# Attention in a fused layer: new values placed by SyncE, gathers ahead of them on GpSimd, a semaphore per gathered tile, and output stores moved around the key loads

### What is the reference?

```python
# B=64, S=32, D=128, HQ=32, HK=8; PAGES=64 of PSIZE=32 rows, NPP=16 pages a sequence, L=512
kc = k_cache[block_table].reshape(bsz, L, HK, D)
vc = v_cache[block_table].reshape(bsz, L, HK, D)
k_all = jnp.concatenate([kc, k], axis=1)          # 512 cached keys and 32 new ones
v_all = jnp.concatenate([vc, v], axis=1)
valid_c = jnp.arange(L)[None, :] < cache_seqlens[:, None]
scores = jnp.einsum('bqhd,bkhd->bhqk', q, k_all) * SCALE      # k_all, v_all repeated HQ // HK = 4 times
scores = jnp.where(valid[:, None, None, :], scores, -1e+30)
probs = jax.nn.softmax(scores, axis=-1)
o = jnp.einsum('bhqk,bkhd->bqhd', probs, v_all)
```

### Which lines change?

New values: SyncE puts them straight into `v` with four transfers a sequence, one for each head of a half, in place of two into `v_new` and four copies by GpSimd; they are loaded one sequence ahead, not two, and SyncE waits until the sequence before has been worked up. Gathers: GpSimd issues them once the mask is made, without the copies before them; each of the four tiles has its own semaphore, GpSimd waits for the gather of two sequences ago where it waited for the last one, and TensorE waits tile by tile. Stores: the store of half 0 of the sequence before stands ahead of the key loads, that of half 1 at the end as it did. At the start SyncE also waits for the clearing of the fifth tile.

```diff
             def load_new_v(b, par):
-                wait(sp, v_new_placed, HALF_HEADS * (b - 1))
-                for half in range(HALVES):
-                    src = scratch["v"][bass.ds(SEQ * b, SEQ), HALF * half:HALF * half + HALF]
-                    sp.dma_start(v_new[:, par, half, :], src.rearrange("s (h d) -> h s d", h=HALF_HEADS))\
-                      .then_inc(v_new_loaded[par], 16)
-            def store(b):
-                for half in range(HALVES):
-                    heads = slice(HALF_HEADS * REP * half, HALF_HEADS * REP * (half + 1))
-                    sp.wait_ge(oT_ready, HALVES * b + half + 1)
-                    sp.dma_start(scratch["o"][bass.ds(b, 1), :, heads, :].rearrange("o d h s -> d (o h s)"),
-                                 oT[:, half, :]).then_inc(o_stored[half], 16)
+                wait(sp, group_done, HALVES * (b - 1))
+                src = scratch["v"][bass.ds(SEQ * b, SEQ), :].rearrange("s (f h d) -> h s f d", f=HALVES, h=HALF_HEADS)
+                for h in range(HALF_HEADS):
+                    rows = slice(SEQ * h, SEQ * h + SEQ)
+                    sp.dma_start(v[rows, par, GATHERS, :].rearrange("s (f c) -> s f c", f=HALVES)
+                                 [:, :, D * h:D * h + D], src[h]).then_inc(v_new_loaded[par], 16)
+            def store(b, half):
+                heads = slice(HALF_HEADS * REP * half, HALF_HEADS * REP * (half + 1))
+                sp.wait_ge(oT_ready, HALVES * b + half + 1)
+                sp.dma_start(scratch["o"][bass.ds(b, 1), :, heads, :].rearrange("o d h s -> d (o h s)"),
+                             oT[:, half, :]).then_inc(o_stored[half], 16)
             def sequence(b, par, source, cache_part=None):
+                if not is_number(b, 0):
+                    store(b - 1, 0)
                 if not is_number(b, 0, BATCH - 1):
                     load_keys(b + 1, 1 - par, par, source)
                 if par == 1 and not is_number(b, BATCH - 1):
                     fetch_pages(b + 2)
-                if not is_number(b, 0, BATCH - 2, BATCH - 1):
-                    load_new_v(b + 2, par)
+                if not is_number(b, 0, BATCH - 1):
+                    load_new_v(b + 1, 1 - par)
...
                 if not is_number(b, 0):
-                    store(b - 1)
+                    store(b - 1, 1)
+            sp.wait_ge(zeroed, 1)
             for b in range(2):
...
-            load_new_v(2, 0)
...
-            store(BATCH - 1)
+            for half in range(HALVES):
+                store(BATCH - 1, half)
...
             def gather(i, par):
-                wait(pool, v_loaded[1 - par], 16 * GATHERS * (i + par))
+                for j in range(GATHERS):
+                    wait(pool, v_loaded[par][j], 16 * i)
...
-                wait_all(pool, pool_passed, (mask_ready, b + 1), (group_done, HALVES * (b - 1)),
-                         (v_new_loaded[par], 16 * HALVES * (i + 1)))
-                for h in range(HALF_HEADS):
-                    rows = slice(SEQ * h, SEQ * h + SEQ)
-                    pool.tensor_copy(v[rows, par, GATHERS, :].rearrange("s (f c) -> s f c", f=HALVES)
-                                     [:, :, D * h:D * h + D], v_new[rows, par, :, :]).then_inc(v_new_placed, 1)
-                wait_all(pool, pool_passed, (v_new_placed, HALF_HEADS * (b + 1)))
+                wait_all(pool, pool_passed, (mask_ready, b + 1), (group_done, HALVES * (b - 1)))
                 for j in range(GATHERS):
                     pool.indirect_dma_start(
...
-                        .then_inc(v_loaded[par], 16)
+                        .then_inc(v_loaded[par][j], 16)
...
-                if n % HK == 0:
-                    pe.wait_ge(v_loaded[b_par], 16 * GATHERS * (i + n // PAIR + 1))
-                    pe.wait_ge(v_new_placed, HALF_HEADS * (2 * i + n // HK + 1))
...
                 for j in range(GATHERS):
+                    if n % HK == 0:
+                        pe.wait_ge(v_loaded[b_par][j], 16 * (i + 1))
...
                 pe.wait_ge(probsT_new_ready, group + 1)
+                if half == 0 and 0 in heads:
+                    pe.wait_ge(v_new_loaded[b_par], 16 * HALF_HEADS * (i + 1))
```

More of the change, by code:

```diff
@@ L486, in attend @@
         v = sb("v", [P, 2, KEY_TILES, HK * D])
-        v_new = sb("v_new", [P, 2, HALVES, D])
         key_pos = sb("key_pos", [P, KEYS])
@@ L511, in attend @@
         kq_loaded = [sem("kq_loaded0"), sem("kq_loaded1")]
-        v_loaded = [sem("v_loaded0"), sem("v_loaded1")]
+        v_loaded = [[sem(f"v_loaded{par}_{j}") for j in range(GATHERS)] for par in range(2)]
         v_new_loaded = [sem("v_new_loaded0"), sem("v_new_loaded1")]
-        v_new_placed = sem("v_new_placed")
         o_stored = [sem("o_stored0"), sem("o_stored1")]
```

### What did one profiled run look like?

One profiled execution on the slowest core, in us unless ns is written; L12 is line 12 of the kernel. 1 busy time (PEld: TensorE's weight loads), 2 busy tenths in 40 slices (PEclk: granted clock), 3 DMA queues, 4 the chain that ended last, 5 costly groups with the idle time before them and its releaser, 6 DMA issues. The chain is left out here.

```text
span 2539.4 us, 56665 instructions
## 1 busy us (share of the span) xinstructions
PE 2409.6 (95%) x15904; PEld 2126.6 (84%) x15904; DVE 1839.6 (72%) x3953; ACT 1645.6 (65%) x4298; POOL 1378.9 (54%) x1482
## 2 busy tenths in 40 slices
PE   8999999999499999999999999999997999999998
PEld 7777777777399999999999999999996677777776
DVE  4499999999488888989899989989886422222222
ACT  4466666666487888888888888988886422222221
POOL 0399999999434445444444444444443444444443
PEclk9999999999799999999999999999998999999999
DMA  5233333333688887788888888887885533323331
GB/s 190 99 96 96 96 109 96 95 96 95 229 290 296 281 299 267 265 300 284 273 294 287 286 276 279 306 274 268 299 286 180 172 94 99 101 90 103 96 97 61
DMA packets 418708, 495.40 MB, mean 195 GB/s; under 512 B 35986, under 2 KB 339138, under 8 KB 416068
## 3 DMA queue, kind: packets, MB, share of 16 engines
q1 hardware_dynamic: 372868, 347.19, 42.2%
q0 software_dynamic: 45760, 147.31, 16.7%
HBM read 290.94 MB, written 88.08 MB: 149 GB/s over the span
## 5 line engine op out<-in xcount | busy, mean ns | idle before, releaser
L846 PE MATMUL banks<-a_probsT,a_v 128*128 128x128 f32 x4096 | 545.6, 276 | 32.8 <-DMA a_v<-in_v_rows,a_vrow_now 29.2
L846 PEld LDWEIGHTS banks<-a_probsT,a_v 128*128 128x128 f32 x4096 | 499.1, 192 | 40.6 <-issue 38.2
L748 DVE TENSOR_TENSOR a_kqlo<-a_kqraw,a_kqhi 128x672 fp32r<-128x672 f32 x512 | 438.3, 856 | 37.2 <-ACT a_kqhi L686 37.0
L758 DVE CUSTOM_DVE_ANT_0 a_scores<-banks,a_mask 128x544 f32<-128x544 f32 x512 | 368.2, 719 | 118.5 <-PE banks L807 97.6
L686 ACT CAST a_kqhi<-a_kqraw 128x672 fp32r<-128x672 f32 x512 | 382.2, 747 | 24.5 <-DMA a_kqraw<-in_k_cacheT 24.5
L702 ACT COPY a_probsT<-banks 128x512 f32<-128x512 f32 x512 | 301.6, 589 | 145.5 <-PE banks L821 144.4
L695 ACT ACTIVATE a_probs<-a_scores,a_nmax 128x544 f32<-128x544 f32 x512 | 387.6, 757 | 6.2 <-DVE a_nmax L758 3.4
L805 PE MATMUL banks<-a_kqhi 128*128 128x272 f32 x1024 | 339.2, 331 | 30.3 <-DVE a_kqlo L748 30.3
L1056 POOL DMA_INDIRECT f_down<-in_down,f_down_now x192 | 216.5, 1128 | 246.2 <-PE banks L1237 200.8
L668 POOL DMA_INDIRECT a_v<-in_v_rows,a_vrow_now x256 | 271.8, 1062 | 113.5 <-issue 61.4
L441 PE MATMUL banks<-p_wh,p_xh 128*128 128x512 f32 x768 | 315.0, 410 | 8.8 <-DVE p_wl L343 7.7
(11 more groups left out here) (125 smaller groups left out, 5020.4 us busy)
## 6 DMA issues: line engine op xcount, KB each, us to landing
a_kqraw<-a_kcache SPq DMA_DIRECT2D x880, 128.0 KB, 5.7
q_scratch<-p_rot_out SPq DMA_DIRECT2D x128, 256.0 KB, 2.3
a_kqraw<-q_scratch SPq DMA_DIRECT2D x64, 512.0 KB, 7.6
o_scratch<-a_oT SPq DMA_DIRECT2D x128, 256.0 KB
f_o_raw<-o_scratch SPq DMA_DIRECT2D x128, 256.0 KB, 2.8
a_kqraw<-in_k_cacheT SPq DMA_DIRECT2D x144, 128.0 KB, 4.9
p_wraw<-in_w_all SPq DMA_DIRECT2D x12, 1024.0 KB, 5.3
v_scratch<-p_vout SPq DMA_DIRECT2D x32, 256.0 KB, 2.0
```

What stands on the lines that cost most here:

```text
L748: dve.tensor_tensor(kqlo[:, n % RING, :].rearrange("d (j s) -> d j s", s=PSIZE), kqraw[:, par, :, n % HK, :], kqhi[:, n % RING, :].bitcast ...
L758: dve.tensor_tensor_reduce(scores[:, par, :].rearrange("q (a k) -> q a k", a=2), ps[:, 2 * par:2 * par + 2, 0:HALF_KEYS], mask[:, (n // HK ...
L846: last = pe.matmul(ps[:, OUT_BANK + half, P * place:P * place + P], v[:, b_par, j, D * (n % HK):D * (n % HK) + D], probsT[:, par, j, :], s ...
```

### How long did it take before?

| what | value |
|---|---|
| time, median of 3 | 2550.86 us (2550.3 to 2555.38) |
| profiled execution: its time, its span | 2541.39 us, 2539.4 us |
| mean granted TensorE clock | 0.987 of full speed |
| busy share of the span: PE, DVE, ACT, POOL | 95%, 72%, 65%, 54% |
| in 860 to 1860 us: PE, DVE, ACT, POOL busy | 973.78, 894.68, 874.84, 470.89 us |
| in the same stretch: DMA share, rate | 0.83, 284 GB/s |
| idle of POOL before L649, nearly all ended by the landing of gathered values | 501.0 us |
| idle of PE before L846, mostly ended by the same | 32.8 us |

### What was predicted before the run?

It took TensorE to set attention's pace, 19.6 us a sequence, and late key loads to stretch the cycle to 19.0 + 6.8 = 25.8 us: about +380 us over 62 loads, taken as +355, giving 2905 us, range 2770 to 3010.

### Faster or slower?

New time over old: 1.1796, so slower.

The changed kernel took 3010.89 us (median of 4, 3008.89 to 3012.26) where the kernel before took 2552.03 (median of 4): a ratio of 1.1796, 95% interval 1.1775 to 1.1816. The forecast was 2905 us with a range of 2770 to 3010: the direction was right, and the time came out just above the range.

What follows compares the result with a forecast made beforehand.

Steps and rivals of the forecast that it cites:

- The order on SyncE: Attention, SyncE's queue: half 0's store ahead of the key loads starts keys some 8 us later; ScalarE stalls about 6.1 us.
- The landing of the last key: Attention, key loads: time after the sixteen key issues until the last key lands, 5.5 us, perhaps shorter while other traffic idles.
- From the split back to the copy: Attention, ScalarE: from a sequence's stalled first key split to the next half 0 output copy, three steps later, 6.8 us.
- The sum: Attention: cycle 19.0 + 6.8 = 25.8 us against 19.6, about +380 us over 62 loads, taken as +355.
- The early loads: Start of attention: the first sequences' keys come from HBM, are issued faster and stall less; part of taking +355, not +380.
- Landings that shorten beside idle traffic: Attention, key loads: landings may shorten while other traffic is idle; the other reason for taking +355, not +380.
- The way to the other side: Attention: keys still land before their split, most of TensorE's 27.1 us returns, about 2528 us; chance of faster 0.07.
- New values on SyncE, a semaphore per tile: Attention: two more new-value transfers on SyncE hide in the landing time; gathers unqueued and per-tile semaphores save at most about 27.1 us.

### Why was the prediction right in its direction and too low in its size?

**The main cause.** The change makes SyncE wait, ahead of the key loads of the next sequence, for the output copy of half 0 of the sequence before, and GpSimd's gathers, released by TensorE, then fall on those late loads. The kernel went from 2552.03 to 3010.89 us. With the store of half 0 alone put back behind the keys it took 2578.64 us, 1.25% over the kernel before in place of 17.96%. With the store left in front but the gathers held until the keys had landed it took 2690.35 us, 321 us less than the changed kernel. With the gathers left out from the third sequence on, and the store in front, it took 2615.58 us. With that store alone moved, in the kernel before, whose gathers then went out later against the keys, it took 2880.71 us. Most of the loss needs both halves of the cause.

**The order on SyncE: right.** The forecast said that the copy comes in the middle of a sequence, so that the keys start some 8 us later than in the kernel before, ScalarE's first split of the next sequence stalls about 6.1 us in each cycle, and nothing makes that up. The trace shows this: SyncE waited 362.5 us at that store, and ScalarE 382.9 us for keys in 48 waits, 8.0 us each, between 800 and 2200 us. When the key loads waited for the same copy but the store itself was left at the end, the kernel took 3009.22 us, as much as the changed one. It is the wait that costs. The stall was there, but longer than forecast.

**The landing of the last key: the step that failed.** The forecast put 5.5 us on it, the median over 126 key transfers in a part of the trace before, and thought that it would if anything fall, since other traffic would be idle during the stall. It measured 6.94 us. Without the gathers it was 1.56 us, and with all gathers behind the keys 1.55 us. So neither 5.5 nor a fall was right: the landing of the last transfer is not the median of many, and here what else was in flight decided. The windows view gives the stretch from the last key issue to the split (us, then busy us and instructions of TensorE, its weight loads, VectorE, ScalarE and GpSimd; granted clock as a share of full speed, DMA share, GB/s), first in the changed kernel and then without the gathers:

```profile
1222.95:1229.89 6.94, 1.71 (x15) 1.47 (x13) 0.37 (x2) 0.00 (x0) 0.00 (x0) 0.90 0.99 359
```

```profile
1208.71:1210.27 1.56, 1.56 (x15) 1.42 (x13) 0.44 (x2) 0.00 (x1) 0.00 (x0) 1.00 0.50 168
```

With gathers in flight the DMA engines were busy 0.99 of that time and still had 6.94 us of work, so the traffic was not idle while ScalarE stalled. The forecast took the gathers for something that could only gain. It did not ask where they would stand against keys that are issued late. TensorE's group released them: first gather at 1217.45 us, in the middle of key issues that ran from 1212.20 to 1222.95. The Trainium skill (DMA: Bandwidth & Descriptors, section "Issuing engines are not separate DMA queues") says that transfers started by different engines run on the same 16 DMA engines and interleave. The trace agrees with this: the last of SyncE's keys took 6.94 us to land beside GpSimd's gathers, and 1.56 us without.

**From the split back to the copy: too short.** From the stalled split to the next copy the forecast took three steps, less the copy, at the pace of before: 6.8 us. It measured 7.46 us, and 6.27 us without gathers; in the kernel before the same way took 6.94 us (1210.62 to 1217.56). The windows view of the changed kernel (columns as above) shows one part of it:

```profile
1203.00:1210.00 7.00, 6.30 (x37) 6.33 (x38) 5.33 (x13) 5.33 (x13) 2.17 (x1) 0.64 0.16 56
1210.00:1220.00 10.00, 10.00 (x89) 10.00 (x88) 9.17 (x27) 9.07 (x20) 1.97 (x2) 1.00 0.74 220
```

and TensorE's timeline the other end of it:

```profile
1203.70 2.04 PE L841 MATMUL banks<-a_probsT,a_v 128*128 128x128 f32 x8 [6.18 <-ACT a_probsT L698]
...
1210.51 1.06 PE L841 MATMUL banks<-a_probsT,a_v 128*128 128x128 f32 x8
```

After 6.18 us of idle the granted clock was 0.64 of full speed on average over these 7 us, a mixture of 1.2 and 2.4 GHz. Eight products took 2.04 us, and 1.06 once the clock was full. Without the gathers the idle was 1.27 us, and the clock was 1.00 in the stretch that answers to it:

```profile
1210.00:1217.00 7.00, 5.65 (x47) 5.17 (x46) 5.48 (x14) 6.22 (x13) 2.17 (x1) 1.00 0.05 14
```

So here a stall cost more than its own length. How much of the 7.46 us the clock makes was not separated.

**The sum.** The forecast's cycle was 25.8 us. One cycle of the changed kernel's trace, from the stalled split at 1202.32 us to the next at 1229.89, took 27.57 us (7.46 to the copy, 20.11 from there to the split): the landing was 1.44 us and the way back 0.66 us longer than forecast, the other terms together 0.38 us shorter. Over all of attention the mean cycle was 26.88 us, +462.6 us in place of the forecast's +380, and attention started 5.5 us later; with the first gathers held until the keys had landed those 5.5 us were gone. The forecast took 25 us off for two reasons. The early loads, whose keys come from HBM, did stall less: seven of them held up their split by 5.1 to 9.1 us, 6.6 on average, the later ones by 8.0. Landings that shorten beside idle traffic did not come; they lengthened.

**The way to the other side.** It was that the keys would land in time and most of TensorE's 27.1 us of waits for values come back. Those waits did go, but the time they would have saved lies inside the stall.

**New values on SyncE, a semaphore per tile.** The forecast said that the two more transfers hide in the landing of the keys. They are issued inside it (1223.23 to 1226.25 us). With the store of half 0 back behind the keys all of these together came to 1.25%; how much of that is theirs was not separated.

### What carries over to other kernels?

On an engine that issues transfers in order, a wait placed ahead of a prefetch moves the whole prefetch to the time of that wait: date the awaited event by the steps of the engine that produces it, and compare with the time at which the buffer came free. When the order of waits changes, look for what every other engine's transfers will then run beside. Size the last landing by what is in flight at that moment, not by the median of a trace in which the transfers lay elsewhere.

### What did the runs show of the hardware?

Sixteen key loads of 128 KB from SBUF to SBUF were issued in 10.33 us where no gathers ran beside them, 0.65 us each, and the last was there 1.56 us later: most of their time is that of their issue. With a sequence's four gathers beside them the last was there 6.94 us after its issue, at a DMA share of 0.99 against 0.50. Issuing 0.6 us sooner after the copy then brought the end only 0.27 us nearer (19.84 us in place of 20.11), as the landing grew to 7.63 us.
